# A second set of PSUM banks for a graph kernel's iterations, and a new order of its PE and ACT lists

## The edit

PSUM is divided anew: XB shrinks from four banks to two, and the two freed ones become a second set for the iterations (`HB[1]` beside `HB[0] = PH`), taken in turn by iteration. A pair's second product goes to PC in place of XB. PE's list takes the turn of a slot's first iteration ahead of the pair's `turn`, except in the first slot of a walk and in the seventh walk, and the turn of the second iteration ahead of `rows`. ACT's list takes `norm1(j)` ahead of `z(j + 1)`. DVE's list keeps its order.

```diff
-    XB = [[ps(ctx, f"l_XB{r}{b}") for b in range(2)] for r in range(2)]
-    PC = [ps(ctx, f"l_PC{b}") for b in range(2)]
+    XB, PC = ([ps(ctx, f"l_{n}{b}") for b in range(2)] for n in ("XB", "PC"))
+    HB = [PH, [ps(ctx, f"l_PH{b}") for b in range(2)]]
...
             def turn(j):
...
-                    if is_d(j - 2):
-                        pe.wait_ge(o_set, 2 * (j - 2 - D0) + b + 1)
+                    if is_d(j - 1):
+                        pe.wait_ge(x3_set, 2 * (j - 1 - D0) + b + 1)
...
             def rows(j):
...
-                    pc_user[b] = (tanh_set, n + 1)
-                    nc.tensor.matmul(XB[j % 2][b][:, :], ones3[:, :], split_out[:, :], start=True, stop=False)
+                    pc_user[b] = (o_set, n + 1)
+                    nc.tensor.matmul(PC[b][:, :], ones3[:, :], split_out[:, :], start=True, stop=False)
...
             def hop_turn(i):
...
-                    pe.wait_ge(*((wk_z, n - 1) if i else ph_user[b]))
+                    if i < 2:
+                        pe.wait_ge(*(ph_user[b], (normed2[b], no2(D0 - 1, b) + 1))[i])
+                    else:
+                        pe.wait_ge(wk_z, n - 3)
                     for k in range(nt):
-                        last = nc.tensor.transpose(PH[b][:, k * P:(k + 1) * P], got[:, k, :], ident[:, :])
+                        last = nc.tensor.transpose(HB[i % 2][b][:, k * P:(k + 1) * P], got[:, k, :], ident[:, :])
...
             for place, sl in enumerate(slots):
                 j, its = sl.pair, sl.its
+                opens = its and (its[0] % IT == 0 or its[0] >= F0)
+                if its and not opens:
+                    hop_turn(its[0])
                 if j is not None:
                     turn(j)
                 if j is not None and MIX < j <= D0:
                     x3(j - 1)
-                for i in its[:1]:
-                    hop_turn(i)
+                if opens:
+                    hop_turn(its[0])
                 if late is not None:
                     turn2(late)
                     prod(late)
                 for i in its[:1]:
                     hop_prod(i)
+                for i in its[1:]:
+                    if i < F0:
+                        hop_turn(i)
                 if late is not None:
                     rows(late)
...
                 for i in its[1:]:
-                    hop_turn(i)
+                    if i >= F0:
+                        hop_turn(i)
...
                 if j is not None:
+                    norm1(j)
                     z(j + 1)
-                    norm1(j)
```

More of the change, by code:

```diff
@@ L1681, in turned_in, with summed_in @@
     def turned_in(j, b):
-        return XB[j % 2][b] if is_d(j) else (PC, PH)[j % 2][b]
+        return XB[b] if is_d(j) else (PC, PH)[j % 2][b]
+    def summed_in(j, b):
+        return XB[b] if is_d(j) else (HB[1], XB)[j % 2][b]
+    assert D0 % 2
     ln1 = Norm(ctx, "l_ln1", lambda j: (width(j, 0), width(j, 1)), on_act="all")
@@ L1880, in _ @@
             pc_user = [(x2_set, 2 * (D0 - 1 - (D0 - 1) % 2) + b + 1) for b in range(2)]
+            xb_user = [None, None]
             ph_user = [(x2_set, 2 * (D0 - 2 + (D0 - 1) % 2) + b + 1) for b in range(2)]
@@ L1895, in turn @@
                     last.then_inc(turned, 1)
+                    if is_d(j):
+                        xb_user[b] = (x2_set, q + 1)
             def x3(j):
@@ L1901, in x3 @@
                         pe.wait_ge(ln1.normed, 2 * j + b + 1)
-                        if not is_d(j) and full(j - 2, b):
+                        if is_d(j):
+                            pe.wait_ge(*xb_user[b])
+                            xb_user[b] = (x3_set, 2 * (j - D0) + b + 1)
+                        elif full(j - 2, b):
                             pe.wait_ge(normed2[b], no2(j - 2, b) + 1)
-                        nc.tensor.matmul(XB[r][b][:, :], ones3[:, :], split_r6[:, :], start=True, stop=False)
+                        nc.tensor.matmul(summed_in(j, b)[:, :], ones3[:, :], split_r6[:, :], start=True, stop=False)
                         if not is_d(j):
-                            nc.tensor.matmul(XB[r][b][:, :], ident[:, :], X2[r][b][:, :, :].rearrange("p t d -> p (t d)"), start=False, stop=False)
-                        nc.tensor.matmul(XB[r][b][:, :], ident[:, :], NR[r][b][:, :, :].rearrange("p t d -> p (t d)"), start=False,
+                            nc.tensor.matmul(summed_in(j, b)[:, :], ident[:, :], X2[r][b][:, :, :].rearrange("p t d -> p (t d)"), start=False, stop=False)
+                        nc.tensor.matmul(summed_in(j, b)[:, :], ident[:, :], NR[r][b][:, :, :].rearrange("p t d -> p (t d)"), start=False,
                                          stop=True).then_inc(x3_sum, 1)
@@ L1927, in rows @@
                     pe.wait_ge(tanh_set, n + 1)
-                    pc_user[b] = (tanh_set, n + 1)
-                    nc.tensor.matmul(XB[j % 2][b][:, :], ones3[:, :], split_out[:, :], start=True, stop=False)
+                    pc_user[b] = (o_set, n + 1)
+                    nc.tensor.matmul(PC[b][:, :], ones3[:, :], split_out[:, :], start=True, stop=False)
                     for k in range(4):
-                        last = nc.tensor.matmul(XB[j % 2][b][:, k * P:(k + 1) * P], HT[b][:, k, :], w32[:, :], start=False, stop=(k == 3))
+                        last = nc.tensor.matmul(PC[b][:, k * P:(k + 1) * P], HT[b][:, k, :], w32[:, :], start=False, stop=(k == 3))
                     last.then_inc(p2_set, 1)
@@ L1955, in hop_prod @@
                             pe.wait_ge(blocks_in, 16 * N_BLOCKS)
-                        nc.tensor.matmul(PH[b][:, 0:nt * P], LH[0:rows, h * P:(h + 1) * P], VB[0:rows, w, 0:nt * P], start=True, stop=False)
+                        nc.tensor.matmul(HB[i % 2][b][:, 0:nt * P], LH[0:rows, h * P:(h + 1) * P], VB[0:rows, w, 0:nt * P], start=True, stop=False)
                         for k in range(nt):
-                            last = nc.tensor.matmul(PH[b][:, k * P:(k + 1) * P], T[b][:, k * P:(k + 1) * P], wht[:, :], start=False, stop=(k == nt - 1))
+                            last = nc.tensor.matmul(HB[i % 2][b][:, k * P:(k + 1) * P], T[b][:, k * P:(k + 1) * P], wht[:, :], start=False, stop=(k == nt - 1))
                     else:
-                        last = nc.tensor.matmul(PH[b][:, 0:nt * P], w31[:, :], T[b][:, 0:nt * P], start=True, stop=True)
+                        last = nc.tensor.matmul(HB[i % 2][b][:, 0:nt * P], w31[:, :], T[b][:, 0:nt * P], start=True, stop=True)
                     last.then_inc(wk_prod, 1)
@@ L1966, in end_prod @@
                     pe.wait_ge(f_th, n + 1)
-                    pe.wait_ge(*pc_user[b])
-                    pc_user[b] = (f_o, n + 1)
-                    nc.tensor.matmul(PC[b][:, 0:nt * P], ones3[:, :], split_out[:, 0:nt * P], start=True, stop=False)
+                    pe.wait_ge(*xb_user[b])
+                    xb_user[b] = (f_o, n + 1)
+                    nc.tensor.matmul(XB[b][:, 0:nt * P], ones3[:, :], split_out[:, 0:nt * P], start=True, stop=False)
                     for k in range(nt):
-                        last = nc.tensor.matmul(PC[b][:, k * P:(k + 1) * P], ZR[i % 2][b][:, k, :], w32[:, :], start=False, stop=(k == nt - 1))
+                        last = nc.tensor.matmul(XB[b][:, k * P:(k + 1) * P], ZR[i % 2][b][:, k, :], w32[:, :], start=False, stop=(k == nt - 1))
                     last.then_inc(f_prod, 1)
@@ L2033, in norm2 @@
                         c = 4 * b + k
-                        rows = X2[j % 2][b][:, k, :] if is_d(j) else XB[j % 2][b][:, k * D:(k + 1) * D]
+                        rows = X2[j % 2][b][:, k, :] if is_d(j) else summed_in(j, b)[:, k * D:(k + 1) * D]
                         if full(j, b):
@@ L2136, in stats2 @@
                         nc.vector.tensor_tensor(X2[j % 2][b][:, :, :], X2[j % 2][b][:, :, :],
-                                                XB[j % 2][b][:, :].rearrange("p (t d) -> p t d", d=D), ALU.add).then_inc(x3_set, 1)
+                                                XB[b][:, :].rearrange("p (t d) -> p t d", d=D), ALU.add).then_inc(x3_set, 1)
                 for b in range(2):
@@ L2141, in stats2 @@
                     for k in range(4):
-                        rows = X2[j % 2][b][:, k, :] if is_d(j) else XB[j % 2][b if full(j, b) else 0][:, k * D:(k + 1) * D]
+                        rows = X2[j % 2][b][:, k, :] if is_d(j) else summed_in(j, b if full(j, b) else 0)[:, k * D:(k + 1) * D]
                         last = nc.vector.bn_stats(ln2.st[:, 4 * b + k, :], rows)
@@ L2155, in rows_out @@
                     dve.wait_ge(o_st[b], o_stores(j, b))
-                    nc.vector.tensor_tensor(O[b][:, :, :], X2[r][b][:, :, :], XB[r][b][:, :].rearrange("p (t d) -> p t d", d=D),
+                    nc.vector.tensor_tensor(O[b][:, :, :], X2[r][b][:, :, :], PC[b][:, :].rearrange("p (t d) -> p t d", d=D),
                                             ALU.add).then_inc(o_set, 1)
@@ L2183, in sums @@
                     w = SUB[1 - b] * P
```

(8 more changed lines are left out.)

## What the kernel has to compute

```python
# third layer: six steps over the edges
for _ in range(6):
    agg = segment_sum(h[src], dst, n)
    h = h + relu((agg / max(deg, 1)) @ Wh.T + bh)
x = x + h
# fourth layer
h = relu(layernorm(x))
h = tanh(gcn_conv(h, edge_index, W31, b31)) @ W32 + b32
x = x + h
```

## Where the time went without the edit

| | before |
|---|---|
| median of 3 runs | 3833.59 us (3824.48 to 3837.3) |
| profiled execution | 3831.11 us, span 3829.4 us |
| PE busy in the span | 2682.7 us (70%) |
| DVE busy | 2152.7 us (56%) |
| ACT busy | 2008.0 us (52%) |
| GpSimd busy | 1428.9 us (37%) |
| 2850 to 3050 us (walks): PE, DVE, ACT, GpSimd busy | 159.02, 148.67, 119.04, 108.33 us of 200 |
| granted TensorE clock from 2850 to 3050 us | 0.91 |

### Its profile

The page is one execution under the profiler, slowest core; times in us unless marked ns, Lnnn a source line. Parts: engine busy times, 40 slices in busy tenths (PEclk is TensorE's granted clock), DMA queues, the critical chain, the costliest instruction groups (busy, mean ns, idle before and its releaser), DMA issues. The chain is left out here.

```text
span 3829.4 us, 45814 instructions
## 1 busy us (share of the span) xinstructions
PE 2682.7 (70%) x11055; PEld 1628.0 (43%) x11055; DVE 2152.7 (56%) x7980; ACT 2008.0 (52%) x4381; POOL 1428.9 (37%) x1507
## 2 busy tenths in 40 slices
PE   4765545566666667899999557787877878775741
PEld 2443324344545445444545322354544545443420
DVE  5533344556668856333333454577777777776620
ACT  1555455556466665455555465555656655563400
POOL 6345434433434245000000000445464646444476
PEclk8777777778887888899999756798888889876865
DMA  4544343334445555343334565444544545433310
GB/s 86 146 131 125 108 114 94 116 97 126 140 125 174 169 157 167 107 138 135 135 136 134 160 226 193 157 150 135 155 144 135 155 135 151 125 112 95 91 59 37
DMA packets 528966, 504.90 MB, mean 132 GB/s; under 512 B 58707, under 2 KB 389956, under 8 KB 528617
## 3 DMA queue, kind: packets, MB, share of 16 engines
q1 hardware_dynamic: 477388, 415.73, 34.2%
q0 software_dynamic: 47184, 85.73, 8.8%
q10 hardware_dynamic: 4172, 0.99, 0.1%
HBM read 246.45 MB, written 260.27 MB: 132 GB/s over the span
## 5 line engine op out<-in xcount | busy, mean ns | idle before, releaser
L1839 POOL DMA_INDIRECT h_G<-step_tab,row_i x294 | 281.3, 957 | 527.2 <-DMA step_tab<-l_NR 252.0
L796 PE MATMUL a_PA<-a_H,w 128*128 128x512 f32 x504 | 302.8, 733 | 197.1 <-ACT a_H L960 159.6
L1839 POOL DMA_INDIRECT h_M<-step_tab,row_i x294 | 283.1, 963 | 222.9 <-PE h_P L1944 142.5
L1559 DVE TENSOR_SCALAR b_Y<-b_BP,col 128x512 f32<-128x512 f32 x148 | 109.9, 743 | 354.4 <-PE b_BP L1513 354.4
L208 ACT ACTIVATE l_ln_sd<-l_ln_mv,lneps 128x8 f32<-128x8 f32 (+1 forms) x136 | 41.0, 302 | 464.5 <-DVE l_ln_mv L2148 291.5
L1513 PE MATMUL b_BP<-b_Z,w 128*128 128x512 f32 x592 | 266.3, 592 | 0.0
L270 POOL DMA_INDIRECT h_G<-msg_tab,row_i x147 | 141.0, 959 | 309.1 <-PE h_P L306 139.8
L1541 ACT ACTIVATE b_Z<-b_BQ,bn 128x512 f32<-128x512 f32 x148 | 115.0, 777 | 257.0 <-PE b_BQ L1505 256.7
L2184 DVE TENSOR_TENSOR_SCAN h_T<-keep,h_T,h_P 128x512 f32<-128x512 bf16 x196 | 223.2, 1139 | 31.4 <-remote 17.1
L796 PEld LDWEIGHTS a_PA<-a_H,w 128*128 128x128 f32 x504 | 104.9, 232 | 319.1 <-ACT a_H L960 191.4
L969 ACT ACTIVATE a_H<-a_PA,col 128x512 f32<-128x512 f32 x252 | 163.4, 668 | 130.8 <-PE a_PA L796 73.9
(11 more groups left out here) (384 smaller groups left out, 6713.4 us busy)
## 6 DMA issues: line engine op xcount, KB each, us to landing
b_HI<-hin_tab SPq DMA_DIRECT2D x148, 256.0 KB, 2.8
y_tab<-b_Y SPq DMA_DIRECT2D x148, 256.0 KB, 2.0
l_Y<-y_tab SPq DMA_DIRECT2D x148, 256.0 KB
l_X<-x_tab SPq DMA_DIRECT2D x148, 256.0 KB
x_tab<-a_X SPq DMA_DIRECT2D x112, 256.0 KB
hin_tab<-a_HI SPq DMA_DIRECT2D x112, 256.0 KB
a_XR<-in_x SPq DMA_DIRECT2D x97, 256.0 KB
out_rows<-l_O SPq DMA_DIRECT2D x97, 256.0 KB
```

The lines of the kernel that those rows point to most:

```text
L796: nc.tensor.matmul(PA[b][:, 0:nt * P], w[:, :], h[b][:, 0:nt, :].rearrange("p t d -> p (t d)"), start=True, stop=True).then_inc(done, 1)
L1559: nc.vector.tensor_scalar(Y[b][:, :], BP[b][:, :], col[:, C_B12:C_B12 + 1], None, ALU.add).then_inc(b_y, 1)
L1839: pool.indirect_dma_start(out=GR_[i % 2][b][:, k, :], out_offset=None, in_=table[:, :], in_offset=bass.IndirectOffsetOnAxis(ap=row_i[:, t ...
```

## A guess before measuring

In the last stage, ACT's order was priced before the walks and DVE's list taken as the long chain in them: 46 + 30 - 50 - 11 = 15 us slower, about 3849 us, between 3782 and 3888 us.

## Measured

The edit cost 0.91% of the run time.

The changed kernel takes 3867.18 us (median of 10 runs, 3857.16 to 3875.91) where the kernel before took 3831.66 us beside it: a ratio of 1.0091 (95% interval 1.0075 to 1.0108), slower by about 35 us. The profiled execution took 3861.14 us, with a span of 3859.4 us against 3829.4 us.

The account below looks back on a forecast made before the run.

Parts of the forecast that it names:

- Edge rows: 12 slots before the walks: the next activation waits for DVE's reciprocals and the first norm, about 3.8 us each, 46 us slower.
- Message rows: 12 slots before the walks: PE's sum starts 3.9 us later, 1.4 us of activation leave; 2.5 us each, 30 us slower.
- Walks: 39 slots gain 1.3 us each as the gather batch moves up, 50 us, plus 11 us in slots of pairs alone.
- eight slots of pairs alone: Slots of pairs alone in the walks: the activation leaves ACT's chain, 11 us faster in all.
- the wait that was named: In the walks, DVE's 3.43 us wait ahead of the second product half, ending 1.6 us after a gather batch.

## Afterwards

### Why the direction was right and the size was not

**Main cause.** ACT's list now holds the first norm ahead of the next pair's activation in the 25 slots before the walks too, and there the activation is the head of the chain. These slots take 311 us in place of 254 us. With ACT's order alone put into the kernel before, they took 311 us and the kernel was slower by 1.7%; with ACT's old order put back there alone, they took 251 us and the kernel was 0.3% faster than before. The gain of the walks, 25 us in five, paid back less than half. What is left is about the 35 us of the medians.

**Edge rows: right.** The prediction had the activation wait for reciprocals and norm, 3.8 us in each of 12 slots. A slot went from 6.16 to 9.81 us, 3.65 us, or 44 us in all against 46 us forecast.

**Message rows: the mechanism was right, the size too large.** The forecast was that PE's sum would start 3.9 us later and 1.4 us of activation would leave the way, 2.5 us a slot. In one slot before and one after, the sum started 4.15 us later against the norm. But it also became shorter: from 2364.80 to 2372.47 us before (7.7 us, at a granted clock of 0.57), from 2403.12 to 2408.42 us and from 2417.28 to 2423.98 us after (5.3 and 6.7 us, at 0.84 and 0.66). So a slot lost 1.3 us, from 13.56 to 14.82 us on the mean of eleven, or 15 us in twelve slots where 30 us were forecast.

**Walks: the step that failed.** The prediction took 61 us off: 1.3 us in each of 39 slots, because the batch of gathers moves up and DVE's wait behind it shrinks, and 11 us through ACT's list in eight slots of pairs alone (slots without an iteration; the list has seven, one ahead of each walk). Measured, five walks became 24.6 us shorter and the sixth 3.0 us longer. What failed is that the gain was counted for every slot, and for the pairs alone on top.

In the five middle slots of a walk (from the scale of its third iteration to that of its thirteenth) the gain was there: a slot went from 22.2 to 20.8 us, 1.4 us each, or 35 us in 25 slots. DVE's idle time in these slots fell by the same 35 us. Of it 22 us lay ahead of its scale, the wait that was named, and 18 us ahead of a pair's first sum, which was not named, while 5 us came back ahead of the sum of output rows. The 1.3 us had been counted without a working, so that the size fits here is in part luck.

At the start and end of a walk (from its first gather to the third scale, and from the thirteenth scale to the next walk's first gather), where the pairs alone stand, there was no gain but a loss: 67.8 us a walk in place of 65.6 us, 11 us in five walks, and the sixth walk gained nothing either. With ACT's new order alone put into the kernel before, start and end took 65.6 us as before, so the 11 us that were forecast from ACT's list were not there. Why start and end became longer is open. That ACT's order helps in the walks held for the middle slots only: it is worth 9 us in five walks by itself, and nothing once PE's turns are ahead (861 us with it and without it).

Nor does the wait at the gathers set the middle slots any longer. With five gathers in place of seven the waits tied to the gathers went away and a middle slot stayed at 20.8 us, because DVE then waited for PE's output rows. In PE's list these stand behind the pair's first product, the iteration's product and, since the change, the turn of the second iteration (0.93 us), and DVE's second scan stands behind them.

**Sum.** 46 + 30 - 50 - 11 = 15 us was forecast. The two profiles show 56.5 us more before the walks, 24.6 us less in five walks, 3.0 us more in the sixth, 0.4 us less after that and 4.4 us less ahead of the stage, 30 us in all, and the medians 35 us. The loss was set 20 us too large and the gain, 61 us against 22 us, at more than twice its size; that these two errors partly cancel is luck.

### What to carry to other kernels

A list that one loop writes for several kinds of slots has to be priced for each kind. The same swap puts an activation off the path where much other work covers it, and puts a whole norm on the path where the activation heads the next slot's chain, so a condition on the kind of slot is worth its line. A gain that was read from a slot in the middle of a loop has to be checked at the loop's start and end as well: here 35 us were gained in the middle slots and 11 us lost at the ends. And before a wait is counted as gain, ask which wait would end last once it is gone: when fewer gathers shortened DVE's wait, it came back as a wait for PE's rows a few instructions later in the same list.

### What the runs showed of the hardware that was not expected

DVE's scale, which reads PSUM and one SBUF tensor, often waited until 1.4 to 1.72 us after the last indirect gather that GpSimd had issued (28 of 36 waits over 1 us in five walks of the changed kernel). No semaphore ties the two, and in one slot the first half of PE's product had ended by its modelled end about 1.5 us sooner (product halves from 3053.41 and 3054.76 us, scale at 3056.12 us). With five gathers in place of seven none of the 21 waits that were left ended so, which shows that the gathers are the cause; by what path is open. The Trainium skill's page "SBUF — State Buffer", section "SBUF: two separate sides", tells of a port pair that VectorE and GpSimd share under an exclusive lock; VectorE takes it with instructions in a mode with two ports, or with two SBUF inputs against a GpSimd instruction that reads SBUF, and through its own ports waits for nobody. The scale has one SBUF input. If it runs in no mode with two ports, that rule would let it pass, and the 2.67 us that it waited in this slot speak against it; whether that port pair is the path no run here tests.

PE's sum of the same six matmuls took 7.7 us before and 5.3 to 6.7 us after, with a longer idle time ahead of the turn before it (6.96 us against 3.73 us). The granted clock was 0.62 over 120 us of these slots before and 0.73 over 120 us after, while PE was busy for 87 us of them before and 64 us after. In these slots the clock did not fall where PE had less to do.
